# Expert stage: two of three products as three fp32r products, weights split for each tile

## The diff under test

The second up product and the down product become three fp32r products each. The first up product, whose result goes into Gelu, stays plain fp32. ScalarE writes the high parts of the weights (for each tile, out of the slot), of the turned rows and of the hidden rows; VectorE subtracts to get the low parts. The buffers of the parts are laid over buffers of the first sweep, for which several small tensors are joined into one. The hidden rows now have one buffer instead of two, the output rows two instead of one. ScalarE takes over the second copy of the turned hidden rows, and TensorE turns the rows of tile n between the two up products.

```diff
+        W2H = ROWS[:, 0:KD * F].rearrange("p (k f) -> p k f", k=KD)
+        W2L = flatA[:, 0:KD * F].rearrange("p (k f) -> p k f", k=KD)
+        W3H = flatA[:, KD * F:2 * KD * F].rearrange("p (k d) -> p k d", k=KF)
+        W3L = W0[:, :].rearrange("p (k d) -> p k d", k=KF)
...
@@ TensorE
+            def expert_up(t1, t0):
...
+                for hf in range(2):
...
+                    product(PB[1 + hf][:, :], lambda k: XST[:, t1[1], k, :],
+                            lambda k: slot_part(slot, k * F + hf * 512, 512), KD, e["b_h1"])
+                if t0 is not None:
+                    held_for[n + 1] = placed(n + 1)
+                    expert_flip(t0)
+                pe.wait_ge(e["sT_lo"], n + 1)
+                for hf in range(2):
+                    at = slice(hf * 512, (hf + 1) * 512)
+                    pe.wait_ge(e["w2_lo"], 2 * n + hf + 1)
...
+                    parts(PB[3 + hf][:, :], lambda k: (XSTH[t1[1]][:, k, :], XSTL[t1[1]][:, k, :]),
+                          lambda k: (W2H[:, k, at], W2L[:, k, at]), KD, e["b_h2"])
...
+            def expert_down(t2):
...
+                for r in range(2):
+                    pe.wait_ge(e["hT_lo"], 2 * n2 + r + 1)
+                    pe.wait_ge(e["w3_lo"], 2 * n2 + r + 1)
+                    for k in range(4 * r, 4 * r + 4):
+                        for i, (a, b) in enumerate(((HBT, W3H), (HBT, W3L), (HBTL, W3H))):
+                            last = pe.matmul(PB[7][:, 0:D], f32r(a[:, k, :]), f32r(b[:, k, :]),
+                                             start=(k == 0 and i == 0), stop=(k == KF - 1 and i == 2))
+                last.then_inc(slot_uses, 1)
...
@@ ScalarE
+                if t2 is not None:
+                    down_weights(t2, 0)
+                    turned_hidden(t2, 0)
+                    turned_hidden(t2, 1)
+                    down_weights(t2, 1)
                 if t0 is not None:
...
+                    turned_rows(t0)
                 if t1 is not None:
...
+                    gelu_b(t1, 0)
+                    gelu_b(t1, 1)
+                if t0 is not None:
+                    up_weights(t0, 0)
+                    up_weights(t0, 1)
                 if t2 is not None:
...
+                    expert_rows(t2)
...
@@ VectorE
+                if t0 is not None:
...
+                    if first(t0, 1):
                         dve.wait_ge(late_in, 16 * 4)
                         dve.wait_ge(z_in, 16)
+                        first_stage(0)
+                if t2 is not None:
+                    for r in range(2):
+                        lower_hidden_b(t2, r)
+                        lower_down(t2, r)
+                if t0 is not None:
+                    lower_turned(t0)
+                for hf in range(2):
+                    if t1 is not None:
+                        mult_b(t1, hf)
+                    if t0 is not None:
+                        lower_up(t0, hf)
+                if t0 is not None and not first(t0, 1) and first(t0, 4):
                     first_stage(num(t0))
```

More of the change, by code:

```diff
@@ L86, in build @@
         SLOT = sb("SLOT", [P, SLOTS, WS])
-        WQ0 = sb("WQ0", [P, KD, D])
-        WKV0 = sb("WKV0", [P, KD, 2 * D])
-        WO0 = sb("WO0", [P, KD, D])
+        W0 = sb("W0", [P, 4 * KD * D])
+        WQ0 = W0[:, 0:KD * D].rearrange("p (k d) -> p k d", k=KD)
+        WKV0 = W0[:, KD * D:3 * KD * D].rearrange("p (k d) -> p k d", k=KD)
+        WO0 = W0[:, 3 * KD * D:].rearrange("p (k d) -> p k d", k=KD)
         WG = sb("WG", [P, KD, NE])
@@ L123, in build @@
         KV = SHARED[:, 2 * KD * P + 2 * D:2 * F].rearrange("p (r d) -> p r d", r=2)
[L124 to L130, removed]
+        ROWS = sb("ROWS", [P, 9 * D])
+        XN = ROWS[:, 0:D]
+        XH = ROWS[:, D:3 * D].rearrange("p (r d) -> p r d", r=2)
+        XT = ROWS[:, 3 * D:4 * D].rearrange("p (k t) -> p k t", k=KD)
+        SC = ROWS[:, 4 * D:5 * D]
+        AO = ROWS[:, 5 * D:6 * D]
+        AT = ROWS[:, 6 * D:7 * D].rearrange("p (k t) -> p k t", k=KD)
+        X2T = ROWS[:, 7 * D:9 * D].rearrange("p (r k t) -> p r k t", r=2, k=KD)
         ST = sb("ST", [P, 2, 6])
@@ L137, in build @@
         HA = sb("HA", [P, KF, P])
-        OH = sb("OH", [P, T, NE])
-        RANK = sb("RANK", [P, T, NE])
+        PICK = sb("PICK", [P, 2 * T * NE])
+        OH = PICK[:, 0:T * NE].rearrange("p (t e) -> p t e", t=T)
+        RANK = PICK[:, T * NE:].rearrange("p (t e) -> p t e", t=T)
         LESS = sb("LESS", [P, NE, NE])
@@ L160, in build @@
         XST = sb("XST", [P, 2, KD, P])
-        HB = SHARED[:, :].rearrange("p (r f) -> p r f", r=2)
+        HB = SHARED[:, 0:F]
         HBT = HA
-        YS = sb("YS", [P, D])
+        HBTL = SHARED[:, F:2 * F].rearrange("p (k t) -> p k t", k=KF)
+        YS = [sb("YS", [P, D])[:, :], PICK[:, :]]
         COEF = [SLOT[:, 0, 0:2048], flatA[:, 0:2048]]
@@ L179, in build @@
         HERE = flatV[:, KF * D:KF * D + T * P].rearrange("p (t m) -> p t m", t=T)
+        W2H = ROWS[:, 0:KD * F].rearrange("p (k f) -> p k f", k=KD)
+        W2L = flatA[:, 0:KD * F].rearrange("p (k f) -> p k f", k=KD)
+        W3H = flatA[:, KD * F:2 * KD * F].rearrange("p (k d) -> p k d", k=KF)
+        W3L = W0[:, :].rearrange("p (k d) -> p k d", k=KF)
+        XSTH = [v.rearrange("p (k t) -> p k t", k=KD) for v in (ROWS[:, 8 * D:9 * D], x2[:, 13 * D:14 * D])]
+        XSTL = [v.rearrange("p (k t) -> p k t", k=KD) for v in (x2[:, 14 * D:15 * D], x2[:, 15 * D:16 * D])]
+        assert after_place + T * (NT + 1) <= 13 * D
         TMPZ = EB[:, 1, :].rearrange("p (a d) -> p a d", a=4)
@@ L269, in build @@
         slot_uses = sem("slot_uses")
-        bnames = """sT_done sT_sb b_h1 b_h2 b_gelu b_mult hT_done hT_a hT_d by_sb""".split()
+        bnames = """sT_done sT_sb sT_hi sT_lo b_h1 b_h2 b_gelu b_mult hT_done hT_hi hT_lo w2_hi w2_lo w3_hi w3_lo
+        by_sb""".split()
         e = {n: sem(n) for n in bnames}
         xs_in = [sem("xs_in0"), sem("xs_in1")]
-        ys_out = sem("ys_out")
+        ys_out = [sem("ys_out0"), sem("ys_out1")]
         pool = sem("pool")
@@ L277, in build @@
         e_up = sem("e_up")
+        e_down = sem("e_down")
         rt_ps = sem("rt_ps")
@@ L342, in sweep_b, with slot_part, up_part @@
                 step(lambda n: ((t - n) // 2, (t - n) % 2) if 0 <= t - n < NT else None)
+        def slot_part(slot, at, n):
+            return SLOT[:, bass.ds(slot, 1), at:at + n].rearrange("p o f -> p (o f)")
+        def up_part(slot, hf):
+            v = SLOT[:, bass.ds(slot, 1), KD * F:2 * KD * F].rearrange("p o f -> p (o f)")
+            return v.rearrange("p (k f) -> p k f", k=KD)[:, :, hf * 512:(hf + 1) * 512]
         def num(jp):
@@ L630, in _ @@
                 v = w
+            settle()
+            gp.nop().then_inc(e_down, 1)
             fetch(2)
@@ L647, in _ @@
             gp.nop().then_inc(rt_high, 1)
-            gp.wait_ge(ys_out, 16 * NT)
+            for r in range(2):
+                gp.wait_ge(ys_out[r], 16 * ((NT + 1 - r) // 2))
             def gather(u):
@@ L685, in product, with parts @@
                     last = pe.matmul(dst, lhs(k), rhs(k), start=(k == 0), stop=(k == chunks - 1))
+                if signal is not None:
+                    last.then_inc(signal, 1)
+            def parts(dst, lhs, rhs, chunks, signal=None):
+                for k in range(chunks):
+                    (lh, ll), (rh, rl) = lhs(k), rhs(k)
+                    for n, (a, b) in enumerate(((lh, rh), (lh, rl), (ll, rh))):
+                        last = pe.matmul(dst, f32r(a), f32r(b), start=(k == 0 and n == 0),
+                                         stop=(k == chunks - 1 and n == 2))
                 if signal is not None:
@@ L861, in _ @@
             drain()
-            pe.wait_ge(tables, 1)
             def placed(n):
@@ L867, in placed, with expert_flip @@
                         for r, (lo, hi) in enumerate([(0, SLOTS - 1)] + SLOTS * [(16, 64)])]
-            held_for = {0: placed(0)}
+            held_for = {}
+            def expert_flip(t0):
+                n = num(t0)
+                if first(t0, 1):
+                    pe.wait_ge(slot_in[0], 16)
+                    pe.wait_ge(s["y_added"], T)
+                else:
+                    for k in range(SLOTS):
+                        pe.wait_ge(slot_in[k], held_for[n][1 + k])
+                    pe.wait_ge(e["sT_lo"], n)
+                pe.wait_ge(xs_in[t0[1]], 16 * t0[0] + 16)
+                flip(PB[0], XS[:, t0[1], :], e["sT_done"])
@@ new lines, in expert_up @@
+            def expert_up(t1, t0):
+                n = num(t1)
+                slot = held_for.pop(n)[0]
+                pe.wait_ge(e["sT_sb"], n + 1)
+                for hf in range(2):
+                    if not first(t1, 1):
+                        pe.wait_ge(e["b_gelu"], 2 * n + hf - 1)
+                    product(PB[1 + hf][:, :], lambda k: XST[:, t1[1], k, :],
[7 more added lines that the diff above has]
+                    pe.wait_ge(e["w2_lo"], 2 * n + hf + 1)
```

(129 more changed lines are left out.)

17 lines of the change are left out of this document (3 added, 14 removed).

## What the kernel has to compute

```python
def geglu(x, w1, w2, w3):            # (256,1024), (256,1024), (1024,256)
    return jax.nn.gelu(x @ w1, approximate=False) * (x @ w2) @ w3
xf = x.reshape(-1, C)                # 2048 tokens, 256 features, fp32
shared = geglu(xf, w1s, w2s, w3s)
idx = jnp.argmax(xf @ Wg, axis=-1)   # one of 8 experts for each token
for e in range(8):
    y = geglu(xf, W1[e], W2[e], W3[e])
    final = final + jnp.where((idx == e)[:, None], y, 0.0)
return (shared + final).reshape(B, T, C)
```

## Where the time went without the edit

| what | before |
|---|---|
| median of 3 runs | 805.13 us (804.56 to 805.87) |
| profiled execution's own time, its span | 806.59 us, 804.8 us |
| PE, DVE, ACT, POOL busy, share of the span | 92%, 60%, 33%, 45% |
| expert stage | from about 321 to 587 us |
| 413 to 482 us: PE, DVE, ACT, POOL busy | 69.00, 12.45, 14.70, 24.81 us of 69 |
| the same stretch: granted TensorE clock | 1.00 of full speed (2.4 GHz) |
| multiply of VectorE out of a bank, 128x512 (x46) | 692 ns |
| Gelu of ScalarE, 128x512 (x46); copy of 128x256 out of a bank | 597 ns; 379 ns |
| last layer: ScalarE copy in SBUF to fp32r, 128x512 | 632 ns |
| subtraction with no GpSimd work beside it, 128x512 to fp32r | 693 ns |

### One profiled run, no edit

The page is one execution under the profiler, slowest core; times in us unless marked ns, Lnnn a source line. Parts: engine busy times, 40 slices in busy tenths (PEclk is TensorE's granted clock), DMA queues, the critical chain, the costliest instruction groups (busy, mean ns, idle before and its releaser), DMA issues.

```text
span 804.8 us, 11748 instructions
## 1 busy us (share of the span) xinstructions
PE 736.4 (92%) x4083; PEld 576.7 (72%) x4083; DVE 479.8 (60%) x818; ACT 264.0 (33%) x497; POOL 364.9 (45%) x304
## 2 busy tenths in 40 slices
PE   5759999999999898899999999999967899999996
PEld 2438878888788787466656665666556799989996
DVE  4789999999999747333111112111257767787653
ACT  1313333343334310122122212221224655466643
POOL 4788898898988842226344234432021111110000
PEclk9869999999999999899999999999998999999999
DMA  9300000100062120504045406000010101000000
GB/s 297 134 21 20 21 20 20 39 20 20 20 264 104 59 66 14 177 18 185 20 184 184 177 20 235 27 22 13 14 40 14 40 27 53 27 27 8 11 17 21
DMA packets 24285, 54.27 MB, mean 67 GB/s; under 512 B 3153, under 2 KB 20305, under 8 KB 23089
## 3 DMA queue, kind: packets, MB, share of 16 engines
q1 hardware_dynamic: 19056, 45.54, 15.7%
q0 software_dynamic: 1872, 5.11, 2.4%
q10 hardware_dynamic: 3312, 3.02, 1.1%
HBM read 46.45 MB, written 7.21 MB: 67 GB/s over the span
## 4 chain that ended last, share of the span: by engine, by line
PE 46%; DVE 11%; issue 5%; ACT 5%; DMA 1%; POOL 0%; ACTq 0%; DVEq 0%; POOLq 0%
PE bank L685 33%; PE bank L940 8%; PE bank L692 3%; DVE SLOT_r L1703 2%; DVE PRODV_r L1703 2%; DVE STC L1776 1%; ACT L1277 1%; ACT XS L1277 1%; DVE NM L1826 1%; ACT SLOT_r L1281 1%; DVE X L1847 1%; DVE SLOT L1844 1%; DVE X L1798 1%; DVE MVC L1778 1%; PE bank L931 1%
## 5 line engine op out<-in xcount | busy, mean ns | idle before, releaser
L685 PE MATMUL bank<-SLOT,XST 128*128 x368 | 163.9, 599 | 0.0
L576 POOL TENSOR_TENSOR PRODV<-SHARED 128x2048 f32<-128x2048 f32 x32 | 144.6, 4520 | 28.4 <-DVE bank L1449 27.9
L685 PE MATMUL bank<-SLOT,HA 128*128 (+1 forms) x624 | 142.4, 381 | 3.3 <-DVE HA L1571 2.0
L685 PEld LDWEIGHTS bank<-SLOT,HA 128*128 128x128 f32 x624 | 117.4, 190 | 37.3 <-issue 12.4
L685 PEld LDWEIGHTS bank<-SLOT,XST 128*128 128x128 f32 x368 | 68.9, 192 | 78.5 <-issue 78.4
L685 PEld LDWEIGHTS bank<-X2T,SLOT 128*128 128x128 f32 x1024 | 121.0, 194 | 1.6
L685 PE MATMUL bank<-X2T,SLOT 128*128 128x128 f32 x1024 | 121.2, 278 | 0.0
L1678 DVE TENSOR_TENSOR SHARED<-bank,G 128x512 f32<-128x512 f32 x46 | 31.8, 692 | 133.0 <-PE bank L685 133.0
L591 POOL DMA_INDIRECT XS<-normal_rows,INV x23 | 24.1, 1048 | 136.1 <-PE bank L692 115.6
L664 POOL TENSOR_TENSOR RS<-VE,MHALF 128x2 f32<-128x2 f32 x16 | 13.1, 818 | 154.2 <-DVE VE L1783 154.2
L1371 DVE TENSOR_TENSOR PRODQ<-bank,SHARED 128x4096 f32<-128x4096 f32 x16 | 70.7, 4418 | 11.2 <-PE bank L685 11.2
(11 more groups left out here) (232 smaller groups left out, 1301.9 us busy)
## 6 DMA issues: line engine op xcount, KB each, us to landing
SLOT<-wexp SPq DMA_DIRECT2D x9, 3072.0 KB, 11.6
expert_rows<-YS ACTq DMA_DIRECT2D x23, 128.0 KB
X<-x SPq DMA_DIRECT2D x16, 128.0 KB, 2.1
SHARED<-ctxT SPq DMA_DIRECT2D x16, 128.0 KB, 2.3
normal_rows<-XH SPq DMA_DIRECT2D x16, 128.0 KB, 1.7
WET<-ctxT SPq DMA_DIRECT2D x4, 512.0 KB, 8.2
out<-X SPq DMA_DIRECT2D x16, 128.0 KB, 1.7
WET<-weT SPq DMA_DIRECT2D x1, 1028.0 KB, 9.0
```

Source lines behind the costliest of these rows:

```text
L576: gp.tensor_tensor(o, pr, v, ALU.mult).then_inc(s["av_prod"], 1)
L685: last = pe.matmul(dst, lhs(k), rhs(k), start=(k == 0), stop=(k == chunks - 1))
```

## On the chip

Change in run time: -3.1%.

The kernel after took 780.75 us (median of 4 runs, 778.46 to 782.91), the kernel before 805.5 us beside it. The ratio is 0.9688 with a 95% interval of 0.9657 to 0.9719: 24.75 us less.

The account below looks back on a forecast made before the run. TensorE alone was taken to bound the expert stage. 805 us less 27 for 23 tiles plus 10 for ends and small waits gave 788, lowered for overlap to 786 us, range 777 to 798.

Parts of the forecast that it names:

- The price of one fp32r product: Expert stage, TensorE: interleaved fp32r products cost 0.232 us at 512 columns and 0.119 us at 256.
- The forecast of 1.2 us a round: Expert stage, TensorE: second up product gains 0.65 us and down product 0.55 us a tile, 27 us in 23 tiles.
- VectorE 8.1 us a round, 9.3 with GpSimd busy: Expert stage: VectorE's work a tile with the added subtractions, still under the new 10.1 us tile.
- The way to the other side: Expert stage: VectorE and GpSimd slow each other to 11.6 us of VectorE a tile, kernel about 815 us; slower given 0.07.
- the loss at the ends: First and last tiles of the expert stage, plus small waits in between: 10 us set against the 27 us gain.
- 6 at the start: First tiles: VectorE also has the butterfly's first stage and weight low parts, and a GpSimd chain is awaited; 6 us lost.
- 2 in the last tile: Last tile: splits and roundings stand between the transposes and the down product; 2 us lost.
- 2 for small waits in between: Expert stage between its first and last tiles: small waits, 2 us lost in all.
- The GpSimd chain: First tiles: the first second-up product waits for a chain of GpSimd work, part of the 6 us given there.

## Afterwards

### Why the prediction was right

**Main cause.** TensorE sets the pace of the expert stage before and after. The two products that changed took 6.9 us of a round as plain fp32 and take 5.7 us as three fp32r products each. A round fell from 11.40 to 10.14 us, and 21 rounds from 239.48 to 213.00 us; that fall of the rounds is 26.5 of the 27.0 us between the two spans. With the splits kept and the products plain again, the 21 rounds took 239.53 us; with the second up product alone the kernel gained 14.1 us and with the down product alone 10.1 us, 24.2 us in sum beside the 24.75 us of both.

**The price of one fp32r product** was read from the last layer of the kernel before, where three are interleaved in the same way: the forecast multiplied by 0.232 us at 512 columns, where its own two rows are 0.24 us apart, and by 0.119 us at 256. In the new place twelve take 2.85 us (0.24 each) and twenty-four take 2.85 us (0.119 each), where 2.8 and 2.9 us were forecast. The forecast of 1.2 us a round met 1.26. The rest is in the turning of the gathered rows: the fp32r product behind it starts 0.13 us after it, where a plain one started 0.21 us after it (with the splits kept and the products plain).

**The splits stay in TensorE's shadow.** The forecast gave VectorE 8.1 us a round, 9.3 with GpSimd busy, against a round of 10.1 us. Measured, once the butterfly's first stage was done (413 to 482 us): 55.46 of 69 us, which is 8.2 us a round, with GpSimd busy for 45.61 us. In the fullest stretch (344 to 413 us), which still holds part of that first stage, VectorE was busy 61.72 of 69 us, 9.1 us a round. With the weights split for the first tile only, VectorE had 26.60 instead of 61.72 us there and a round still took 10.13 us. The way to the other side, VectorE at 11.6 us a round and 815 us in all, did not come about. Its 815 us was no sum of its own terms either: against the 11.3 us of the kernel before, 23 tiles at 11.6 us add 7 us, and the 10 us at the ends would have made it 822.

**The mis-sized term was the loss at the ends.** The prediction put 10 us against the gain of 23 tiles: 6 at the start, 2 in the last tile, 2 for small waits in between. At 1.26 us each, 23 tiles gain 29.0 us; from the first turning (a transpose on TensorE) of gathered rows to the last output copy (ScalarE's copy of a tile's down product out of its bank) the stage became 23.4 us shorter. So the ends cost 5.6 us:

- The start cost about 0.6 us, not 6. Two up products and one down product are 1.9 us shorter there by these prices, and the time to the first output fell by 1.28 us, from 24.46 to 23.18. TensorE waited 1.4 us for VectorE's multiply, where it waited 0.4 us before. The GpSimd chain, for which the first fp32r up product was to wait, cost next to nothing: with the weights split for the first tile only, and the first up product at full clock, that wait was 0.18 us. Luck has a part in it: the lowered clock in the first up product, told below, cost 2.2 us before and only 1.7 us after; at equal clocks the start would have cost about 1.1 us.
- The last tile cost 5.0 us, not 2: it took 9.91 instead of 5.52 us between the last two output copies, although its down product should have been 0.6 us shorter. In it TensorE had a wait of 3.6 us for the low part of the down weights, and then a down product at half clock. With a plain down product for the last tile alone, the wait was 0.79 us, the granted clock stayed at 1.00, and 9.91 us became 5.38. The half clock was no term of the prediction.
- The small waits in between are 0, not 2.

The errors at the two ends had opposite signs and partly cancelled, which is luck. The prediction's time of 786 us, its sum of 788 lowered for overlap, was 5 us too high.

**What was not foreseen and not settled.** In the spans, the part behind the last output copy is 2.72 us shorter after. 2.0 us of it lie in one store, that of the last tile's rows, for which the first gather of the last layer waits. The chain of work that ended last has it as 3.75 us before and 1.70 us after:

```profile
590.95 3.75 DMA expert_rows<-YS
```

```profile
566.67 1.70 DMA expert_rows<-YS
```

Six variants of the changed kernel all have 1.7 us there, also the one with a single output buffer as before. Whether a part of the rearrangement does this, or chance in the one trace of the kernel before, stays open. The difference between the medians (24.75 us) is smaller than that between the spans (27.0 us) because the profiled execution of the kernel before was 1.1 us above its median (806.59 to 805.5) and that of the kernel after 1.1 us below its own (779.64 to 780.75).

### What to carry to other kernels

Where TensorE is full, price a replaced product by the distance between starts in a stretch of the same kernel that interleaves such products, not by the mean duration (0.28 us here for products that start 0.119 us apart), and multiply by the rounds; those prices carried the result to 0.06 us a round. Helper work on other engines was free here as long as it was shorter than the new round, even at 61.72 of 69 us busy, but it was paid where the pipeline ran empty: look at the last tile by itself, and reckon with a lowered clock behind a wait like this one (behind 3.6 us all 24 products of the last tile ran at half clock in one trace and about 15 of 24 in another; behind 0.8 us none did). When an engine gets more work, a store or buffer that it used to wait for at no cost may hold up the next round (with one output buffer instead of two, 21 rounds took 215.89 instead of 213.00 us).

### What the runs showed of the hardware

Where both read SBUF, VectorE and GpSimd slowed each other in this stage, in the rows below as if each waited for the whole instruction of the other. Timeline of after, a subtraction with both operands in SBUF beside two additions of GpSimd:

```profile
454.49 0.64 POOL L639 TENSOR_TENSOR WORK<-TMPH 128x257 f32<-128x257 f32 x1
454.59 1.62 DVE L1826 TENSOR_TENSOR PRODQ_r<-SLOT,ROWS_r 128x1024 fp32r<-128x1024 f32 x1
...
455.09 1.62 POOL L640 TENSOR_TENSOR WORK<-TMPH 128x257 f32<-128x257 f32 x1
```

The subtraction takes 1.21 to 1.23 us where GpSimd is idle; here it ends at 456.21 us, about 1.1 us after the first addition ended (455.13 us), as if it had begun only then. The second addition takes 0.64 us alone and here ends at 456.71 us, 0.5 us after the subtraction. Two of GpSimd's groups of multiplies and additions, 344 to 551 us, after and then with the weights split for the first tile only:

```profile
L637 POOL TENSOR_SCALAR TMPH<-WORK,HIC 128x257 f32<-128x257 f32 x48 | 40.7, 859 | 0.6
...
L640 POOL TENSOR_TENSOR WORK<-TMPH 128x257 f32<-128x257 f32 x12 | 18.5, 1541 | 0.0
```

```profile
L637 POOL TENSOR_SCALAR TMPH<-WORK,HIC 128x257 f32<-128x257 f32 x48 | 22.3, 477 | 0.6
...
L640 POOL TENSOR_TENSOR WORK<-TMPH 128x257 f32<-128x257 f32 x12 | 7.7, 642 | 0.0
```

Before the change they took 477 and 640 ns. That is where GpSimd's extra busy time comes from: 859 instead of 477 ns, and 1541 instead of 642 ns, for the same instructions; these two groups alone hold 29 of the 51.5 us by which GpSimd was busier (416.4 instead of 364.9 us). The Trainium skill ("SBUF — State Buffer", section "Who interferes with whom") says that a VectorE instruction with two SBUF inputs contends with a GpSimd instruction that reads SBUF, and calls the shared port pair an exclusive lock; these rows agree.

The granted clock at the start of the stage was not set by the change. In the profile of after, the eight records of the first up product took 5.39 us, in that with the weights split for the first tile only 3.70 us, both behind the same idle time of 2.56 us; with the products plain again they took 3.69 us behind 2.53 us. Windows of after over the second half of that product, then of the run with the weights split for the first tile only over nearly all of it (us, busy us of PE, PEld, DVE, ACT, POOL, granted clock, DMA share, GB/s):

```profile
325.50:328.40 2.90, 2.90 (x6) 1.06 (x5) 2.69 (x3) 0.00 (x0) 0.99 (x1) 0.58 0.18 47
```

```profile
322.80:326.40 3.60, 3.60 (x9) 1.64 (x10) 3.57 (x4) 0.02 (x1) 2.73 (x2) 1.00 0.00 0
```

The kernel before had it too:

```profile
323.00:326.00 3.00, 2.25 (x5) 1.15 (x6) 2.13 (x1) 0.38 (x1) 2.85 (x2) 0.50 0.57 123
326.00:329.00 3.00, 3.00 (x6) 1.21 (x5) 0.00 (x0) 0.60 (x1) 0.95 (x1) 0.57 0.69 287
```

Its two up products of the first tile took 9.1 us from start to end, those of the next tile 6.9 us. So 1.7 of the 2.3 us by which the start was shorter with the weights split for the first tile only (20.87 instead of 23.18 us to the first output copy) is the clock, not the splits. The same may be part of the up to 5.6 us by which runs of one kernel differ here; the traces, one for each kernel, can't show that.
